# Two fused layers with routed experts: other steps for side work, and eight heads in a stack copy

**Trace summary.** The page is one execution under the profiler, slowest core; times in us unless marked ns, Lnnn a source line. Parts: engine busy times, 40 slices in busy tenths (PEclk is TensorE's granted clock), DMA queues, the critical chain, the costliest instruction groups (busy, mean ns, idle before and its releaser), DMA issues.

```text
span 884.4 us, 16419 instructions
## 1 busy us (share of the span) xinstructions
PE 765.2 (87%) x5562; PEld 387.2 (44%) x5562; DVE 556.9 (63%) x1370; ACT 458.0 (52%) x919; POOL 481.2 (54%) x711
## 2 busy tenths in 40 slices
PE   4598898887989898869888799999999999899785
PEld 2234353443444444424444255555555556455311
DVE  4243746353464635335897688878888887778444
ACT  1455665564656566444014365556555555555573
POOL 3643647273565646473555555748557584363442
PEclk8798999998999999979856699999999999999955
DMA  3762125415262422240833132342432414322141
GB/s 88 117 159 96 59 74 59 86 58 72 72 82 75 66 91 72 85 41 17 233 46 45 55 73 83 108 116 108 112 122 91 121 71 115 130 78 105 38 120 37
DMA packets 76371, 76.85 MB, mean 87 GB/s; under 512 B 13353, under 2 KB 69026, under 8 KB 76288
## 3 DMA queue, kind: packets, MB, share of 16 engines
q1 hardware_dynamic: 71776, 70.76, 31.3%
q0 software_dynamic: 3552, 4.24, 1.9%
q10 hardware_dynamic: 960, 0.79, 0.8%
HBM read 13.37 MB, written 6.92 MB: 23 GB/s over the span
## 4 chain that ended last, share of the span: by engine, by line
PE 43%; POOL 20%; issue 12%; DVE 9%; SPq 6%; ACT 5%; DMA 3%; ACTq 1%; another core or an unknown queue 1%; POOLq 0%; DVEq 0%
PE ring_mr_pv L1073 7%; POOL squares_experts L1853 6%; PE av_er L1054 5%; PE av_er L838 4%; SPq L730 4%; POOL token_list L1898 3%; PE misc L876 3%; PE ring_mr_pv L1032 3%; PE misc L1114 3%; PE misc L1122 3%; DVE ffn_stack L1659 3%; POOL parts_rows L1842 3%; PE ring_mr_pv L822 3%; ACT q_stack_probs L1282 2%; PE ring_mr_pv L1028 2%
## 5 line engine op out<-in xcount | busy, mean ns | idle before, releaser
L1171 ACT ACTIVATE squares_experts<-ring_mr_pv 128x512 f32<-128x512 f32 x320 | 184.0, 603 | 163.0 <-PE ring_mr_pv L822 153.8
L1282 ACT ACTIVATE q_stack_probs<-av_er 128x512 f32<-128x512 f32 x320 | 175.2, 596 | 146.7 <-PE av_er L1054 144.2
L1659 DVE TENSOR_REDUCE ffn_stack<-ring_mr_pv 128x1 f32<-128x512 f32 (+3 forms) x352 | 206.2, 633 | 17.0 <-PE ring_mr_pv L1032 13.9
L1853 POOL TENSOR_SCALAR_AFFINE_SELECT squares_experts<-squares_experts 128x640 f32<-128x640 f32 (+2 forms) x192 | 87.0, 485 | 151.4 <-ACT squares_experts L1171 147.3
L1994 POOL TENSOR_SCALAR_AFFINE_SELECT q_stack_probs<-q_stack_probs 128x512 f32<-128x512 f32 x128 | 81.5, 657 | 95.0 <-ACT q_stack_probs L1282 94.4
L822 PE MATMUL ring_mr_pv<-q_stack_probs,k_stack_tiles 96*128 96x512 bf16 (+3 forms) x512 | 112.2, 309 | 9.5 <-DMA k_stack_tiles<-parts_rows 5.7
L1028 PE MATMUL ring_mr_pv<-mask,ident_b 64*128 64x128 bf16 (+2 forms) x704 | 110.5, 257 | 5.2 <-DVE ffn_stack L1659 4.8
L838 PE MATMUL av_er<-squares_experts,v_ones_stack 128*32 128x512 f32 (+3 forms) x1024 | 98.1, 456 | 19.5 <-POOL squares_experts L1853 19.5
L822 PEld LDWEIGHTS ring_mr_pv<-q_stack_probs,k_stack_tiles 96*128 96x128 bf16 x512 | 46.2, 102 | 88.4 <-issue 42.8
L1359 DVE TENSOR_TENSOR prep_project<-misc,parts_rows 128x512 f32<-128x512 f32 x32 | 22.1, 691 | 56.7 <-ACT parts_rows L1185 56.6
L876 PE MATMUL misc<-xnT_tanh,ffn_stack 128*128 128x512 f32 x96 | 54.4, 649 | 0.4 <-DVE prep_project L1359 0.4
(11 more groups left out here) (218 smaller groups left out, 1424.7 us busy)
## 6 DMA issues: line engine op xcount, KB each, us to landing
k_stack_tiles<-squares_experts SPq DMA_DIRECT2D x39, 578.0 KB
q_stack_probs<-parts_rows SPq DMA_DIRECT2D x192, 64.0 KB, 2.6
k_stack_tiles<-parts_rows SPq DMA_DIRECT2D x180, 64.0 KB, 2.6
prep_project<-prep_project SPq DMA_DIRECT2D x36, 64.0 KB
ffn_stack<-prep_project SPq DMA_DIRECT2D x36, 64.0 KB
x_all<-L_attn_hidden_states SPq DMA_DIRECT2D x8, 256.0 KB, 4.7
rows<-sg_tile_out SPq DMA_DIRECT2D x8, 256.0 KB, 3.0
squares_experts<-L_ffn_W SPq DMA_DIRECT2D x1, 2048.0 KB
```

The lines of the kernel that those rows point to most:

```text
L1171: nc.scalar.activation(squares[:, c % 2, slot], ring[:, n % RING], ACT.Square)\
L1282: nc.scalar.activation(probs[:, u % 2, group_at(n)].rearrange("p h q -> p (h q)"), er[:, n % ER], ACT.Exp, scale=EXP_SCALE).then_inc(exp_d ...
L1659: nc.vector.tensor_reduce(maxima[:, i, h0:h0 + heads], mr[:, (MB * b + n) % MR, 0:heads * keys].rearrange("p (h k) -> p h k", h=heads), AX ...
L1853: g.affine_select(out=view, in_=view, compare_op=ALU.is_ge, fill=0.0, base=0, pattern=pattern, channel_multiplier=-1).then_inc(masked1.sem, 1)
```

**Old kernel.**

| | before |
|---|---|
| median of 3 runs | 888.83 us (880.32 to 895.56) |
| profiled execution, its own time | 886.16 us |
| its span in the profile | 884.4 us |
| TensorE matmuls busy | 765.2 us (87%) |
| VectorE busy | 556.9 us (63%) |
| GpSimd busy | 481.2 us (54%) |
| ScalarE busy | 458.0 us (52%) |

**Computes.**

```python
def layer0_attn(xn):                       # 16 heads, 16 features, 8 values a head
    q, k, v = heads(xn @ Wq) * 16 ** -0.5, heads(xn @ Wk), heads(xn @ Wv)
    A = tril((q @ k.T) ** 2)               # what the scan over chunks adds up to
    return merge((A @ v) / (A.sum(-1) + 1e-5)) @ Wo

def layer0_ffn(xn):                        # int weights / 127, 384 hidden
    return (silu(xn @ wg.T) * (xn @ wu.T)) @ wd.T

def layer1_attn(xn):                       # 16 heads of 8, 4 key heads
    q, k, v = rope(xn @ Wqa @ Wqb), rope(k_of(xn @ Wkva @ Wkvb)), v_of(xn @ Wkva @ Wkvb)
    return merge(softmax(causal(q @ k.T * 8 ** -0.5)) @ v) @ Wout + bout

def layer1_ffn(xn):                        # one of 8 experts for each token
    h = xn * rsqrt(mean(xn * xn) + 1e-6) * rms_w
    s = softmax(h @ gate_w.T); e = argmax(s)
    return (silu(h @ W1[e] + b1[e]) @ W2[e] + b2[e]) * max(s)

xn = layernorm(x); x = x + layer0_attn(xn) * silu(layer0_ffn(xn))
xn = layernorm(x); x = x + layer1_attn(xn) * silu(layer1_ffn(xn))
```

**Patch.** Step numbers of side work move: the ropes' sums, casts and splits of batches 0 and 1 of the second layer, the scatters of the token lists, the gather, cast and transpose of the lists, the rows of the expert input and their write, one gate matmul, and the loads of the expert results with the tanhs on them. The input loads of batches 3 to 7 are issued one per turn and not all in turn 0; the small weights are loaded at step 10. A stack copy takes eight heads from 128 partitions and no longer four from 64, so that a group has 12 copies and not 24; for this the columns of Wq and Wk are reordered across eight heads. Batch 0's first group keeps the pieces of four heads and so has its own reordered weights (`wqk_first`); the reordering takes six VectorE operations in place of four, two of them behind the first normalisation.

```diff
@@ -30,7 +30,7 @@
 PARTS = 6
 Q_PART = (0, 0, 0, 1, 1, 2)
 K_PART = (0, 1, 2, 0, 1, 0)
-STACK_IN = 4 * PARTS * 16
+STACK_IN = 2 * PARTS * 16
 
 
 KH = 4
@@ -80,15 +80,15 @@
 
 
 ATTEND_AT = (3, 5, 7, 8)
-XN_AT, QK_AT, GATE_AT, UP_AT, DOWN_AT = 0, (2, 4, 19, 23), (7, 24, 28), (13, 26, 33), 36
+XN_AT, QK_AT, GATE_AT, UP_AT, DOWN_AT = 0, (2, 4, 19, 23), (7, 24, 27), (13, 26, 33), 36
 SMALL_AT, TURN_SMALL_AT, COMBINE_AT = (6, 8, 14, 16, 18), 27, 27
 V1_AT, OT1_AT, S1_AT, XN2_AT, LG_AT = 9, 15, 17, 29, 35
 PART1_AT, REST_AT, PARTS23_AT = (3, 5, 20, 24), (4, 6, 21, 25), (5, 7, 22, 26)
 STATS_AT, RSTD_AT, NORM_AT = 7, 8, 23
-FINISH_AT, STATS2_AT, RSTD2_AT, RMS_AT, NORM2_AT, ROWS_AT, WRITE_ROWS_AT = 18, 19, 20, 21, 25, 27, 35
+FINISH_AT, STATS2_AT, RSTD2_AT, RMS_AT, NORM2_AT, ROWS_AT, WRITE_ROWS_AT = 18, 19, 20, 21, 25, 32, 36
 
 LOGIT_STEPS, EXP_AT, CUM_AT = (36, 37, 38, 39), 1, 2
-CHOICE_STEPS, RANK_AT, PLACE_AT = (0, 1, 11, 12, 13, 14, 15, 16), 10, (15, 16, 17, 18)
+CHOICE_STEPS, RANK_AT, PLACE_AT = (0, 1, 11, 12, 13, 14, 15, 16), 10, (14, 16, 18, 21)
 LAST_CHOICE_STEPS, LAST_RANK_AT, LAST_PLACE_AT = (0, 1, 8, 9, 10, 11, 12, 13), 7, (11, 12, 13, 14)
 CHOICE_OPS = len(LOGIT_STEPS) + len(CHOICE_STEPS)
 ONEHOT_OP, PLACED_OP, SCORE_OP = 5, 8, 11
@@ -154,14 +154,14 @@
 
 EARLY = 2
 Q_AT, V_AT = (5, 7, 9), 13
-SUM_AT, PART1B_AT, SPLIT_AT, STACK_AT = (11, 12), (13, 14), (13, 14), 17
+SUM_AT, PART1B_AT, SPLIT_AT, STACK_AT = (8, 10), (9, 11), (11, 16), 17
 LATE_Q_AT, LATE_SUM_AT, LATE_STACK_AT = (16, 18, 21), (24, 25), 3
 LATE_PART1B_AT, LATE_SPLIT_AT = {False: (26, 27), True: (34, 35)}, {False: (26, 29), True: (34, 36)}
 O_LAST_AT, OT_AT, S_AT, SCALE_S_AT = 6, 9, 12, 15
 FIRST_TILE, LAST_TILE = STEPS + 2, STEPS * (B - 1) - 4
-TABLE_AT, LISTS_AT, FLOAT_AT, TURN_LISTS_AT, FETCH_FROM = 14, 20, 23, 25, 30
+TABLE_AT, LISTS_AT, FLOAT_AT, TURN_LISTS_AT, FETCH_FROM = 14, 18, 26, 27, 30
 GATHER, TX, TH, PRE, TANH, TM, TY, TADD, SEND, WEIGHTS = -12, 0, 3, 4, 5, 7, 9, 10, 14, 12
-Y_AT, Y_TANH_AT = 8, 10
+Y_AT, Y_TANH_AT = 11, 17
 
 
 def first_bank(step):
@@ -394,6 +394,7 @@
 
         wqk_in = r_prep.take([D, 2, 2 * P])
         wqk = r_prep.take([D, 2, 2, P])
+        wqk_first = r_prep.take([D, 2, P])
         w_int = r_prep.take([P, 2 * NC + NC, P], I32)
         w_rows = r_prep.take([P, 2 * NC + NC, P])
         rest = r_prep.take([P, 2, 2, T])
@@ -606,7 +607,7 @@
                 wait_for(eng, stack1_in[g], b - 1 if g == 0 else b, STACK_IN - 1)
             else:
                 for half in range(2):
-                    eng.wait_ge(first_in[half], STACK_IN // 2)
+                    eng.wait_ge(first_in[half], STACK_IN)
 
         def prep_over(eng):
 
@@ -647,10 +648,9 @@
                 wait_for(sp, part3_done, b, 2 * g + 1)
                 for i in which:
                     dst, order = ((q_stack1, Q_PART), (k_stack1, K_PART))[i]
-                    for half in range(2):
-                        for r, part in enumerate(order):
-                            sp.dma_start(dst[FD * r:FD * r + FD, GH * g + 4 * half:GH * g + 4 * half + 4, :],
-                                         parts[64 * half:64 * half + 64, i, part, g, :]).then_inc(stack1_in[g].sem, 16)
+                    for r, part in enumerate(order):
+                        sp.dma_start(dst[FD * r:FD * r + FD, GH * g:GH * g + GH, :], parts[:, i, part, g, :])\
+                            .then_inc(stack1_in[g].sem, 16)
 
             def stack_first_queries():
 
@@ -701,10 +701,10 @@
                     load_x(2)
                 if step == 0 and batch(t):
                     stack1(t, 1, (0, 1))
-                if t == 0 and step == 2:
+                if t == 0 and step == 10:
                     load_small()
-                    for b in range(3, B):
-                        load_x(b)
+                if step == 14 and 3 <= t + 3 < B:
+                    load_x(t + 3)
                 if step == 20 and batch(t + 1) and t >= 0:
                     stack1(t + 1, 0, (0, 1))
                 if t == 0 and step == 10:
@@ -810,7 +810,7 @@
             def scores1(b, n):
                 c, slot = divmod(n, SLOTS)
                 if slot == 0 and c < 2 and b == 0:
-                    pe.wait_ge(first_in[c], STACK_IN // 2)
+                    pe.wait_ge(first_in[c], STACK_IN)
                 elif slot == 0 and c % 2 == 0:
                     stacked(pe, b, c // 2)
                 if STEPS * b + n >= RING:
@@ -860,7 +860,10 @@
                     wait_for(pe, xnT_done, b, 0)
                     if b == 0:
                         pe.wait_ge(wqk_done, 4)
-                pe.matmul(bank, wqk[:, i, g], xnT[:, b % 2], start=True, stop=True).then_inc(made["qk"].sem, 1)
+                    elif b == 1:
+                        pe.wait_ge(wqk_done, 6)
+                weights = wqk_first[:, i] if b == 0 and g == 0 else wqk[:, i, g]
+                pe.matmul(bank, weights, xnT[:, b % 2], start=True, stop=True).then_inc(made["qk"].sem, 1)
 
             def turn_weights():
                 pe.wait_ge(w_scaled, 1)
@@ -1802,12 +1805,22 @@
             norm_stats(0)
             nc.vector.memset(v_ones1, 0.0).then_inc(v_ones1_done, 1)
             dve.wait_ge(wqk_sem, 32)
-            for i, factor in enumerate((Q_SCALE, 1.0)):
-                for g in range(2):
-                    nc.vector.tensor_scalar(wqk[:, i, g].rearrange("d (a f h) -> d a h f", a=2, h=4),
-                                            wqk_in[:, i, P * g:P * g + P].rearrange("d (a h f) -> d a h f", a=2, f=FD),
-                                            factor, None, ALU.mult).then_inc(wqk_done, 1)
+            factors = (Q_SCALE, 1.0)
+
+            def order_weights(i, g):
+                nc.vector.tensor_scalar(wqk[:, i, g].rearrange("d (f h) -> d h f", h=GH),
+                                        wqk_in[:, i, P * g:P * g + P].rearrange("d (h f) -> d h f", f=FD),
+                                        factors[i], None, ALU.mult).then_inc(wqk_done, 1)
+
+            for i in range(2):
+                nc.vector.tensor_scalar(wqk_first[:, i].rearrange("d (a f h) -> d a h f", a=2, h=4),
+                                        wqk_in[:, i, 0:P].rearrange("d (a h f) -> d a h f", a=2, f=FD),
+                                        factors[i], None, ALU.mult).then_inc(wqk_done, 1)
+            for i in range(2):
+                order_weights(i, 1)
             normalise(0)
+            for i in range(2):
+                order_weights(i, 0)
             dve.wait_ge(v_ones1_done, 1)
             nc.vector.memset(v_ones1[:, :, :, HD:HD + 1], 1.0).then_inc(v_ones1_done, 1)
             nc.vector.memset(nobody, NOBODY).then_inc(nobody_done, 1)
```

**Forecast.** The prediction took TensorE to bound most of the kernel, with only its idle time (about 119 us) recoverable. Terms of 3, 2, 3 and 3 us summed to about 11 us, from 889 to 878 us, range 864 to 891 us.

**After the run.** New time over old: 0.9647, so faster.

| | before | after |
|---|---|---|
| median | 889.55 us (880.32 to 895.56, 4 runs) | 855.32 us (853.94 to 856.03, 4 runs) |
| ratio, 95% interval | | 0.9647 (0.9572 to 0.9721) |
| profiled execution, its own time | 886.16 us | 854.77 us |
| its span | 884.4 us | 853.0 us |
| TensorE matmuls busy | 765.2 us | 756.1 us |

By the medians the kernel became 34 us faster, about three times the 11 us that were forecast, and the runs now lie within some 2 us of each other where they were spread over 15 us. Of the 31.4 us between the two spans, 9.1 us are shorter matmuls at a higher granted clock (the same 5,562 matmuls) and 22.3 us are idle time of TensorE: (884.4 - 765.2) - (853.0 - 756.1).

A forecast was written before the change was run, and what follows sets the result against it.

The forecast's parts named there:

- The step that failed: Masks of both layers: TensorE waits 19.5 us, mostly for other causes; moving scatters and ropes wins back 2 us.
- steady turns of both layers stay as they are: Steady turns of both layers: the change was forecast to leave them as they are.
- The copies: Batch 0's second group: stack copies go from 24 issues to 12; 3 us of TensorE's 5.7 us k-stack waits won back.
- The input loads: Five input loads no longer queue behind batch 0's second-group stack copies; counted within the same 3 us as those copies.
- The result tanhs: End: tanhs start seven steps later; waits of 5.5 us (ScalarE) and 5.1 us (TensorE) go, 3 us taken for crowding.
- The fear that the end would give back more than the stalls return: Strongest opposite case: crowded tanhs delay exponentials, later row and list work hits VectorE's maxima; 908 us, slower by over 2%: 0.06.
- The lists: List gather: cast three steps later; VectorE's 3.4 us and TensorE's 4.6 us waits go to about 1, winning 3 us.
- The ropes: Ropes of batches 0 and 1 stop holding GpSimd for a cast; counted with the scatters in one 2 us.
- The added reorderings of the weights: Start: two small added VectorE reorderings are hidden behind the normalised input's transposes.
- the four terms: Forecast gains: copies with input loads 3 us, scatters with ropes 2 us, lists 3 us, result tanhs 3 us.

**Why the prediction was wrong.**

**The main cause, not seen: the scatters of the token list and the rows behind them.** Four scatters of about 1 us each stood in a row on GpSimd between two masks (the steps that put zeros above the diagonal of the squared scores), and the rows of the expert input stood on VectorE ahead of the copy that TensorE's transposes wait for. Spreading the scatters and moving the rows five steps back, with nothing else changed, took the kernel to 870.7 us, 0.979 of the time before (0.974 to 0.984): some 19 of the 34 us. Of the 16.8 us between the two profiled executions, 9.9 us are one turn that had a stall (54.3 to 44.4 us) and 3.6 us the three steady turns to batch 6 (134.6 to 131.0 us). The eight-head copies alone gave 8 to 9 us and the second-layer moves alone about 14 us; the three add up to more than 34 us, so in part they win back the same time.

**The step that failed** is "TensorE waits 19.5 us for the masks, but most of it has other causes, so I take 2 us", with its close that "steady turns of both layers stay as they are". The 19.5 us were read rightly; nothing stood behind the discount. TensorE's waits for masks fell to 6.8 us in the changed kernel. Of the 12.7 us that went, 5.2 us are one wait beside the ropes (7.1 to 1.9 us); the scatters alone took 6.3 us out of the first layer's turns (9.4 to 3.1 us). Before the change a timeline of a steady turn shows four scatters, a mask behind them without a gap, and TensorE waiting for that mask, 1.2 to 1.8 us in each of five turns. The later rows were not priced at all, and they decide whether the spread pays: with the scatters alone spread, the kernel took 884.7 us, because a scatter then delayed the factor that GpSimd makes for the rows, and TensorE waited 3.1 to 3.2 us for VectorE in each of four turns. The rows were not moved alone.

**The stall.** About 10 us of the kernel before were one turn in which VectorE, ScalarE and TensorE stood for 4 to 6 us and the clock fell to its lower level for 6.8 us. The prediction read this turn as steady. Stalls of this kind, in which VectorE and ScalarE wait over 3 us for something that the profile cannot name, appeared in all four profiled kernels with the scatters in a row and in none of the six with the scatters spread. The mechanism is open: in the kernel before, the scatters had left the transfer engines some 7 us before TensorE stood, and the engines are as occupied in kernels without the stall.

**The copies: undersized, and put in the wrong place.** 3 us were taken from TensorE's 5.7 us of waits for the k stacks, as a matter of batch 0's second group. But the two waits stood at 75.9 and 170.9 us, in later turns, and every group of every batch has half the issues. With the eight-head copies alone the kernel took 883.5 us (0.990, about 8.5 us); taking them out of the changed kernel cost 5 to 7 us, not clear of noise. The waits for the k stacks fell to 2.0 us with the copies alone and are gone in the changed kernel. 24 issues held SyncE's queue for 15.1 us of a half turn of some 22 us, and 12 hold it for 7.7 us; that this slack gave the rest of the gain is argued from the timelines, not shown. The input loads, named in the same term, gave nothing (888.0 us, 0.999 with the loads alone): of 5.2 us gained at batch 1, 1.6 us were left at batch 6 and none at the end.

**The result tanhs: mechanism right, size off.** The prediction took 3 of 5 us because 32 tanhs in 22 steps might crowd the exponentials. They did not: the last stretch fell from 44.1 to 37.5 us, and by as much (to 37.3 us) with the second-layer moves alone, which took the kernel to 875.6 us (0.984). The fear that the end would give back more than the stalls return was unfounded.

**The lists: about right.** 3 us were forecast, as a later cast would no longer hold VectorE for a transfer and TensorE behind it; VectorE's wait went from 3.4 to 1.6 us, TensorE's 4.6 us went, and the stretch that holds them is 2.5 us shorter. No run isolated it.

**The ropes: undersized.** They were part of the same 2 us as the scatters. The stretch in which they run fell by 7.6 us in the changed kernel, with one wait of TensorE for a mask going from 7.1 to 1.9 us, but only by 2.6 us with the second-layer moves alone; how the rest depends on the other moves was not tried.

**The added reorderings of the weights: no cost seen, as forecast.** The start up to batch 0's MLP output took 69.5 us and 67.7 us before, but it took 69.4 us also with the scatters alone spread, where nothing is added.

The range ended at 864 us, some 9 us above the result: three of the four terms were set well below the waits that they were read from, all in the same direction, and the stall was in none of them.

**What to carry to other kernels.**

In a pipeline bound by one engine, look for a row of side instructions on a slower engine between two instructions that the bound engine waits for, and price it per turn: 1.2 to 1.8 us in each of five turns were 6.4 us here, as much as the whole end gave back (6.6 us). When such a row is spread, follow what comes behind it in the same queue: here the spread alone gave 6 us, and 19 with the dependent rows moved out of the way. An early gain can be given back later, as that of the loads was, so measure at fixed points of the schedule and not only at the end.

**What the runs showed of the hardware.**

A copy from 64 partitions to 8 ran at 66 packets of 1 KB a us, one from 64 to 16 at 113 and one from 128 to 16 at 116: the rate went with the smaller number of partitions and not with the number of issues (24, 24 and 12 for a group). Engines that are occupied are not engines that move much, nor a sign of a stall: in the kernel before they were occupied for 0.98 of the time from 200 to 208 us at 58 GB/s, and over the whole run the packets of SyncE's queue took 31.3% of the engines' time before and 43.8% after, for the same 70.8 MB, in the faster kernel. The times of the four runs were spread over 15 us before and over 2 us after; why the changed kernel repeats itself better was not tried.
